# Graph and mixture-of-experts kernel: the first layer's weights loaded after block 21 of the edge scatter instead of block 28, and the hidden phase entered one block earlier

### What does this kernel compute?

```python
edge_index = stack([src, dst])                  # 100,000 edges, 6,250 nodes
x = x + L0_gnn(layernorm(x), edge_index, edge_attr_64, ...)
x = x + L0_ffn(layernorm(x), ...)               # 8 experts, the same two for all nodes
x = x + L1_gnn(layernorm(x), edge_index, W)     # normalised sums of messages
x = x + L1_ffn(layernorm(x), ...)               # 8 experts, the best one for each node

def L0_gnn(x, edge_index, edge_attr, u, batch, W1, b1, W2, b2):
    src = edge_index[0]
    sums = segment_sum(edge_attr, src); counts = segment_sum(1, src)
    edge_attr_agg = sums / maximum(counts, 1)
    combined = concatenate([x, edge_attr_agg, u[batch]], axis=1)   # 256 + 64 + 128
    return relu(combined @ W1 + b1) @ W2 + b2
```

### What was edited?

Two constants. `XH_AT` is the first block whose columns ScalarE sets inside the hidden phase, behind its wait for the bias term that is computed from the weights. `WEIGHTS_AT` is the block after whose load the sync engine's queue waits for the transposes (`s_rawT`) and issues the four loads of weights.

```diff
@@ -46,9 +46,9 @@
 NS = 4
 FAR = 65536.0
 ROOT_AT = 20
-XH_AT = 28
+XH_AT = 27
 A2_AT = 42
-WEIGHTS_AT = 28
+WEIGHTS_AT = 21
 ZHALF = 7
 CT = ET // G
 ZSEM = (0, 1, 2, 2, 3, 3, 4, 4)
```

### What does the profiler show before the change?

How to read it: one execution, slowest core, us unless ns; L and a number is a source line. 1 busy time by engine, 2 the same in 40 slices (tenths; PEclk the granted TensorE clock), 3 DMA queues, 4 the chain that set the end, 5 groups by cost and what they waited for, 6 DMA issues and landing times.

```text
span 3272.4 us, 49254 instructions
## 1 busy us (share of the span) xinstructions
PE 2268.7 (69%) x14349; PEld 2076.5 (63%) x14350; DVE 2012.1 (61%) x3304; ACT 880.7 (27%) x2321; POOL 2037.9 (62%) x1707
## 2 busy tenths in 40 slices
PE   0000177789999667996778763777887765698997
PEld 0000066678888667776778753666666655598997
DVE  8789897433333212664666657865665563588887
ACT  0000022200000000334444422344444422254544
POOL 5777877777777771012444435567777721287886
PEclk9999998855555555998999986899998985699999
DMA  6543355554444341220111114567777733322231
GB/s 204 150 116 85 87 147 154 151 160 113 117 113 117 85 106 63 76 69 27 43 42 47 45 64 128 142 166 189 190 195 193 191 90 112 77 63 78 63 86 35
DMA packets 341516, 358.58 MB, mean 110 GB/s; under 512 B 209280, under 2 KB 248560, under 8 KB 341125
## 3 DMA queue, kind: packets, MB, share of 16 engines
q1 hardware_dynamic: 209538, 196.84, 20.5%
q0 software_dynamic: 105984, 93.52, 12.6%
q10 hardware_dynamic: 25853, 66.46, 6.6%
HBM read 234.90 MB, written 122.85 MB: 109 GB/s over the span
## 4 chain that ended last, share of the span: by engine, by line
POOL 32%; PE 26%; issue 16%; DVE 13%; DMA 7%; DVEq 3%; ACT 2%; another core or an unknown queue 0%; SPq 0%; POOLq 0%; ACTq 0%
POOL sorted L996 27%; PE ps L2139 4%; DMA x_rows<-mid 3%; PE ps L2158 3%; PE ps L2039 3%; PE ps L2149 3%; DVEq L1605 2%; POOL h_lo L1035 2%; DVE hT L1615 2%; PE ps L1990 2%; DVE yb L1880 2%; PE ps L2017 2%; PE ps L2094 1%; PE ps L2096 1%; PE ps L2095 1%
## 5 line engine op out<-in xcount | busy, mean ns | idle before, releaser
L1990 PE MATMUL ps<-big 128*128 128x65 f32 x2380 | 528.5, 419 | 116.4 <-DVE big L1371 64.4
L1073 POOL DMA_INDIRECT mid<-h_rows,idx_a x400 | 484.7, 1212 | 181.9 <-issue 113.1
L1990 PEld LDWEIGHTS ps<-big 128*128 128x128 f32 x2380 | 514.0, 331 | 132.1 <-issue 131.3
L1005 POOL TENSOR_TENSOR rstd<-var,neg_half 125x2 f32<-125x2 f32 (+1 forms) x100 | 71.5, 715 | 452.6 <-DVE var L1422 452.6
L1370 DVE COPY mid<-big 128x28 f32 (+1 forms) x85 | 21.4, 252 | 476.3 <-PE ps L1990 282.6
L996 POOL DMA_INDIRECT sorted<-yb,idx_a x200 | 239.3, 1197 | 84.0 <-issue 60.3
L996 POOL DMA_INDIRECT sorted<-wk,idx_a x200 | 237.6, 1188 | 61.0 <-issue 61.0
L996 POOL DMA_INDIRECT sorted<-mid,idx_b x200 | 237.4, 1187 | 61.0 <-issue 60.7
L996 POOL DMA_INDIRECT sorted<-xh,idx_b x200 | 237.3, 1187 | 61.0 <-issue 61.0
L2158 PE MATMUL ps<-adj,h_in_r 128*128 128x304 f32 (+3 forms) x980 | 238.5, 369 | 44.1 <-issue 40.1
L1615 DVE TENSOR_TENSOR hT<-ps,mid 128x608 bf16<-128x608 f32 (+3 forms) x245 | 254.8, 1040 | 0.1
(11 more groups left out here) (331 smaller groups left out, 6599.6 us busy)
## 6 DMA issues: line engine op xcount, KB each, us to landing
h_in_r<-h_parts SPq DMA_DIRECT2D x245, 256.0 KB
big<-sorted ACTq DMA_DIRECT2D x85, 469.0 KB
sorted<-hT SPq DMA_DIRECT2D x73, 469.0 KB
mid<-in_L_ffn_w SPq DMA_DIRECT2D x16, 1024.0 KB
hid_x<-hT ACTq DMA_DIRECT2D x25, 500.0 KB
mid<-hid_x SPq DMA_DIRECT2D x25, 500.0 KB
h_parts<-h_part_r SPq DMA_DIRECT2D x25, 500.0 KB
mid<-h_rows,idx_a POOLq DMA_INDIRECT x400
```

The source lines that it names most:

```text
L1005: nc.gpsimd.tensor_tensor(out_, in_, neg_half[:, 0:in_.shape[1]], ALU.pow).then_inc(done, 1)
L1073: nc.gpsimd.indirect_dma_start(mg4[:, s, i, :], None, h_rows, bass.IndirectOffsetOnAxis(idx4[:, s, i:i + 1], 0)).then_inc(s_gk[s], 16)
L1990: i_ = mm(banks[:, bass.ds(o_, CW)], node_hot[:, s % 2, i, :], rows2[:, s, i, 0:CW], start=False, stop=True, skip_group_check=True)
```

### How fast was the old version?

| | us |
|---|---|
| median of 3 runs | 3276.83 |
| lowest, highest | 3274.19, 3286.16 |
| profiled execution | 3274.19 |
| its span | 3272.4 |

### What was expected?

The prediction took GpSimd's scattering of edge rows to bound the first 1,230 us. It added 45 us of GpSimd idling to 3276.8 us and took off 3 us returned, giving 3319 us, range 3303 to 3338.

### Faster or slower?

Run time went up by 1.4%.

| kernel | median us | lowest to highest |
|---|---|---|
| before | 3277.83 | 3274.19 to 3286.16 (4 runs) |
| after | 3325.39 | 3322.24 to 3329.49 (4 runs) |

The medians of the four runs each are 47.6 us apart. The ratio of the kernel after to the kernel before, taken over more executions than these (eleven of the kernel after, 3320.4 to 3339.2 us), is 1.0137, with a 95% interval of 1.0122 to 1.0151: the kernel is 45 us slower, between 40 and 49.5 us. The profiled execution of the kernel after took 3339.18 us, its span 3337.4 us.

A forecast was written before the change was run, and what follows sets the result against it.

The forecast's parts named there:

- GpSimd's puts bound the stretch, so a hole in them reaches the end: First 1,230 us: 800 back-to-back puts on GpSimd, 0.3 us between them, bound the kernel; everything behind the last chunk's sums waits.
- The queue stands from about 302 to 399 us and nothing in the change moves the transposes: Sync engine's queue: stands until the transposes, run on TensorE from 395.29 us for 3.68 us, after VectorE's chain.
- Block 22's rows land at about 410 us, GpSimd is through with block 21 at about 366 us, 45 us of stall: Scatter at block 22: its rows come behind four weight loads, issued in 2.5 us; GpSimd idles some 45 us.
- 3 us return as puts and VectorE no longer compete around 400 us: Scatter around 400 us: puts and VectorE no longer compete, which takes 3 us off the loss.
- The weights, sooner there, end ScalarE's wait for the bias, and this is off the path: ScalarE's wait for the bias: weights ready sooner end it; not on the path, no size given.
- TensorE's sums hide nothing and add nothing: TensorE's group sums: idle time until the last chunk, 34.5 us just ahead of it, so they neither hide nor add stall.
- The way out: VectorE's chain to the transposes: shortened, wait ends by 355 us, nothing starves, about 3276 us; within half a per cent 0.05.

### Why the prediction of a slower kernel held

The main cause: the sync engine's queue is in order, and the change puts its wait for the transposed edge ends ahead of the load of edge block 22. The transposes end at about 400 us in either kernel, because VectorE's chain sets them. From 302 to 400 us the queue loads no edge rows, while GpSimd, whose back-to-back puts bound the first 1,230 us, uses up the blocks already loaded at 14.9 us each. It runs dry at 364.3 us and restarts at 411.7 us: 47.4 us idle. Of the shift, 45.1 us are left when TensorE starts the last groups, and the kernel is 45 us slower by the ratio of all its runs (40 to 49.5), 47.6 us by the medians of four. That the medians are just the stall's 47.4 us apart is chance.

Forecast were 3319 us, a loss of 42 us; measured were 3325.4 us, with every one of the four runs above 3319. The mechanism held, and its sizes were a few us short.

Point by point:

- *GpSimd's puts bound the stretch, so a hole in them reaches the end.* Held. Of the 47.4 us, 45.1 us are still there when TensorE starts the last chunk's groups. In a second pair, run apart from the first, the changed kernel and one with the weights at their old place, where only ScalarE enters the hidden phase a block earlier, are 45.8 us apart at that point and 46.1 us in the time.
- *The queue stands from about 302 to 399 us and nothing in the change moves the transposes.* Held: TensorE began them at 396.17 us, before at 395.29 us. With the wait alone moved and the weights left where they were, GpSimd still idled 42.5 us.
- *Block 22's rows land at about 410 us, GpSimd is through with block 21 at about 366 us, 45 us of stall.* Slightly short at both ends: 411.7 us and 47.4 us, 49.0 us when the changed kernel was run again. The 366 us were the time at which block 21's last rows had landed and the next load went out; GpSimd itself was done at 364.3 us. The part that the four weight loads add is small. The first put followed the load's issue by 9.4 us with them ahead (402.35 to 411.71 us) and by 6.8 us without (400.12 to 406.96 us), and their issue held the load back by another 2.5 us. The Trainium skill, "DMA: Bandwidth & Descriptors", section "Queues, rings and completion order", says that each DMA engine takes a ring's descriptors in ring order. By that, a load behind other loads of its queue is started later, and the 2.6 us between 9.4 and 6.8 us agree.
- *3 us return as puts and VectorE no longer compete around 400 us.* About right in size: 47.4 us less 0.3 us of ordinary gap, less 45.1 us, is 2.0 us. They are the slow puts of the kernel before: it took 16.5 us for the ten of block 24 (394.54 to 411.08 us) and 15.2 us for those of block 25, against 14.9 us for an ordinary block, while the kernel after took 15.0 us for its first ten behind the stall. That competition with VectorE made them slow was only argued; no run separates it from the traffic of that moment.
- *The weights, sooner there, end ScalarE's wait for the bias, and this is off the path.* The wait ended: 30.2 us before, none after. Yet the hidden phase did not begin earlier. ScalarE now stood 64.6 us for the puts of block 22, and its first copy of transposed nodes came at 443.6 us against 431.0 us. Neither showed in the time, since TensorE still idled 34.9 us before the last chunk. With the weights behind block 25 they came early and nothing starved, and the kernel was 0.19% faster (interval 0 to 0.38%): early weights buy little, if anything.
- *TensorE's sums hide nothing and add nothing.* Held in both pairs in which the kernel without the stall was profiled too. On the chip where the kernel before took 3362 us, GpSimd also waited for ScalarE's lists of places, and most of these waits are there without a stall: 32.7 us with the weights behind block 25, 29.6 us with them behind block 21, so that some 3 us of the stall were hidden. ScalarE sets the lists between its loads of sorted rows, whose buffers TensorE's sums must free, and these sums began later there (683.5 us with the weights behind block 25, 659.4 us in the kernel before in its own trace); that this lag is what makes the lists late was argued and not shown. GpSimd's waits for edge rows and for lists after 364 us are together 79 us with the weights behind block 21, 80 us with only the wait there, 44 us behind block 23 and 33 us behind block 25. TensorE's last groups started at 1314.9, 1315.7, 1279.7 and 1269.0 us, the same steps to about 1 us. The time itself rose by only 36.6 us with the weights behind block 21 and a stall of 49.3 us, but its interval (24 to 51 us) includes the whole stall. What is missing of the stall in that time, if it is more than noise, was made up behind the scatter and not in it: the last groups start 45.8 us later with the weights behind block 21 than behind block 25, but the two spans are only 36.7 us apart, as the message products (line 2139) took 667.9 us from first to last in the first and 679.0 us in the second. Why is open.
- *The way out (VectorE's chain shortened by an idle GpSimd).* It did not come: the transposes ran 0.9 us later.

How the stall depends on the place shows the mechanism best. Behind block 21 GpSimd idles 47 to 49 us, behind block 23 17.2 us, behind block 25 nothing; each block loaded ahead of the wait takes off its 14.9 us, until the buffers outlast it. On one chip the step from block 21 to block 23 is 32.1 us: 29.8 us for two blocks, and the rows were usable 2.2 us earlier (411.84 against 414.07 us). The second constant (ScalarE's entry into the hidden phase at block 27 and not 28), by itself, changed nothing (ratio 1.0002, 0.9987 to 1.0018), and with it left at 28 and the weights behind block 21 the stall was there all the same.

The stall was one of issuing, not of bandwidth: from 300 to 400 us the DMA engines were busy 11% of the time after and 33% before. The Trainium skill, "DMA: Bandwidth & Descriptors", section "Issuing engines are not separate DMA queues", says that DMAs issued from several engines share the same 16 DMA engines and that several issuers save the sequencer's time alone. Here the blocked sequencer was nearly the whole loss: 42.5 us of stall with its wait alone, 49.3 us with the weights too. No run gave the weights to another issuer.

Open: why the same kernel took 3362 us on one chip and 3278 to 3282 us in the other runs is not settled, as the kernel before was not profiled on the slower one. The nearest kernel that was, with the weights behind block 25 and no stall, started the last groups 29.4 us later than the kernel before in its own trace, and its message products took 679.0 us against 629.1 us, at a granted clock of 0.87 against 0.92 in that stretch.

### What carries over to other kernels?

A semaphore wait in an in-order DMA queue holds every load behind it, also those that have nothing to do with it. Before moving one forward, take from the trace when the semaphore comes and when the bounding engine runs out of what is already buffered: the loss is about the landing time less that moment, and it is zero as long as the buffers outlast the wait. A transfer that nobody on the path waits for gains little by going earlier: here 0.19%, at most 0.38%.

### What did the runs show of the hardware that was not expected?

Nearly the same program met another limit on another chip. On the chip where the kernel before took 3362 us, the kernel with the weights behind block 25 had GpSimd wait 32.7 us for ScalarE's lists after 420 us; with the second constant alone, on the chip where the kernel before took 3282 us, it was 0.3 us. Neither has a stall for edge rows. Two windows each, first of the kernel with the weights behind block 25, then of the kernel before in its first profile, which took 3274 us (busy us and instructions of PE, PEld, DVE, ACT, POOL, then the granted clock, DMA share, GB/s):

```profile
433.00:533.00 100.00, 75.90 (x531) 64.28 (x530) 72.10 (x43) 27.18 (x71) 79.58 (x68) 0.86 0.49 143
533.00:633.00 100.00, 75.38 (x509) 64.17 (x509) 67.78 (x40) 27.00 (x67) 78.52 (x67) 0.79 0.49 144
```

```profile
433.00:533.00 100.00, 81.38 (x649) 70.78 (x648) 86.60 (x53) 32.18 (x85) 79.58 (x68) 0.91 0.52 154
533.00:633.00 100.00, 76.53 (x572) 66.07 (x572) 66.25 (x43) 26.91 (x70) 79.58 (x68) 0.85 0.51 150
```

In the hidden phase TensorE's mean granted clock was 0.86 and 0.79 against 0.91 and 0.85, which is less time at 2.4 GHz and more at 1.2 GHz, and it got through 1040 instructions against 1221. The sums then began at 683.5 us, against 659.4 us in the kernel before and 644.8 us with the second constant alone. The kernels compared also differ in one or both constants, and whether the clock alone made this lag was not tested.
